# A graph kernel's edge sort in two lists, with deeper loads of its second edge list

## What was changed

The edges are split by column: list A has columns 0 to 1215 (155,648 edges), list B the rest (44,352). Each has its own DRAM buffer, counts, block starts and windows: 202 windows for A, 96 for B. The last of the four ranking chunks is list B's. ScalarE does all counts of B and of `dst` by sums of signs. A's windows are summed at the end of the section with attention, with loads from ScalarE's queue and no z rows beside them; B's are summed in the next section, where GpSimd adds the first z row and VectorE the second. The accumulator now lies in the region XT. The attention loop runs three tiles deep instead of two. The pair loads of the second graph layer have four groups of buffers instead of two, each group waits for the group four before it, and every second group is issued on ScalarE's queue.

```diff
+CA = 1216
+EA = Q * CA
+EB = E - EA
+NWA = -(-((EA + NT * (W1 - 1)) // W1) // 2) * 2
+NWB = -(-((EB + NT * (W1 - 1)) // W1) // 8) * 8
+NW1 = NWA + NWB
...
-    rows_d = nc.dram_tensor("rows_by_src", (E + W1 + Q * EPAD, ED + 1), F32, kind="Internal").ap()
+    rows_a_d = nc.dram_tensor("rows_by_src_a", (EA + W1, ED + 1), F32, kind="Internal").ap()
+    rows_b_d = nc.dram_tensor("rows_by_src_b", (EB + W1 + Q * EPAD, ED + 1), F32, kind="Internal").ap()
...
-        CHUNKS = ((0, 192), (192, 640), (640, 1088), (1088, EC))
+        CHUNKS = ((0, 192), (192, 704), (704, CA), (CA, EC))
...
-                    step("carry", b, dve.tensor_copy(first_src[:, b:b + 1], pqkv[:, b % 4, n - 1:n]))
+                    if carries:
+                        step("carry", b, dve.tensor_copy(first[:, b:b + 1], pqkv[:, b % 4, n - 1:n]))
...
-            for k in range(len(CHUNKS)):
-                rank_chunk(k)
+            for k in range(len(CHUNKS) - 1):
+                rank_chunk(k, first_src)
+            dve.wait_ge(ranked, len(CHUNKS) - 1)
+            sort_dve(dve, ch, src_b_tools, hi_src[:, CA:EC], W1, EB, win1_b[:, NWA:NW1], win1_s[:, NWA:NW1], first_src_b,
+                     (src_b_sums, src_b_summed, 0), win1_base[:, NWA:NW1])
+            rank_chunk(len(CHUNKS) - 1, first_src_b)
             dve.wait_ge(ranked, len(CHUNKS))
-            sort_dve(dve, ch, dst_tools, hi_dst, W2, win2_b, win2_s, first_dst)
+            sort_dve(dve, ch, dst_tools, hi_dst[:], W2, E, win2_b[:], win2_s[:], first_dst, (dst_sums, dst_summed, 0))
...
+            # VectorE, behind attention: list A
+            dve.memset(acc[:], 0.0).then_inc(xt_free, 1)
+            for g in range(NWA + 2):
+                if g < NWA:
+                    dve.wait_ge(a_win_in[g % A_WINS], g // A_WINS * 16 + 16)
+                    dve.scalar_tensor_tensor(out=a_hot(g)..., in0=keys..., scalar=win1_base[:, g:g + 1], in1=iota_f...,
+                                             op0=ALU.subtract, op1=ALU.is_equal).then_inc(a_hot_ready, 1)
+                if g >= 2:
+                    add_window(g - 2, blocks[(g - 2) % 8])
...
+            # ScalarE: its loads
+            for g in range(NWA):
+                if g >= A_WINS:
+                    act.wait_ge(a_summed, g - A_WINS + 1)
+                act.dma_start(a_win(g), rows_a_d[bass.ds(starts[g % 8], W1), :]...).then_inc(a_win_in[g % A_WINS], 16)
...
+            # TensorE: its sums
+            for g in range(NWA):
+                pe.wait_ge(a_hot_ready, g + 1)
+                if g >= 4:
+                    pe.wait_ge(a_added, g - 3)
+                for r in range(R1):
+                    mm = pe.matmul(pqkv[:, g % 4, 0:P], a_win(g)..., a_hot(g)..., start=(r == 0), stop=(r == R1 - 1))
+                mm.then_inc(a_summed, 1)
...
                 pool.tensor_tensor(Rt(t), Rt(t), z_rows[0:P, 2 * u * D:(2 * u + 1) * D], ALU.add).then_inc(z_in_added, 1)
-                pool.wait_ge(z_in_added, t + 1)
-                pool.tensor_tensor(Rt(t), Rt(t), z_rows[0:P, (2 * u + 1) * D:(2 * u + 2) * D], ALU.add).then_inc(z_added, 1)
...
+            # VectorE, list B: hot(g), add(g - 2), and from g = 10 on one z addition in two windows
+                if g >= Z_FROM and (g - Z_FROM) % 2 == 0 and turns < NT:
+                    add_z_out(turns)
+                    turns += 1
...
-    U, RU, PU = 16, 8, 8
-    pw_in = sbuf(s56, "pw_in", [128, U * 4], I32)
+    U, RU, PU, PQ = 16, 8, 8, 4
+    pw_in = sbuf(s56, "pw_in", [128, PQ * PU * 4], I32)
...
-    def load_pairs(sp, i, summed=None):
+    def load_pairs(eng, q, summed=None):
-        start = load_values(sp, win2_s, i * U, U, E)
-        for s in range(U):
-            if summed and s % PU == 0:
-                at(sp, summed, i * U + s + PU - U, passed["sp"])
-            sp.dma_start(pw_in[:, s * 4:(s + 1) * 4], ...).then_inc(pairs_in[s // PU], 16)
+        start = load_values(eng, win2_s, q * PU, PU, E)
+        if q >= PQ:
+            eng.wait_ge(summed, (q - PQ + 1) * PU)
+        for s in range(PU):
+            eng.dma_start(pairs_of(q * PU + s), ...).then_inc(pairs_in[q % PQ], 16)
...
-            for i in range(1, NW2 // U):
-                load_pairs(sp, i, win_summed)
+            for q in range(PQ, NW2 // PU, 2):
+                load_pairs(sp, q, win_summed)
...
+            # ScalarE, between its parts of the tiles
+            for i in range(NW2 // U):
+                if part_of(i) == "tiles":
+                    parts(2 * i)
+                if i and 2 * i + 3 < NW2 // PU:
+                    load_pairs(act, 2 * i + 3, win_summed)
+                if part_of(i) == "tiles":
+                    parts(2 * i + 1)
```

More of the change, by code:

```diff
@@ L203, in count_block @@
                 at(dve, block_counted, b - 1, passed["dve"])
-            dve.tensor_scalar(mask[:, u * EC:(u + 1) * EC], hi[:], iota_f[:, bass.ds(b, 1)], 0.0,
+            dve.tensor_scalar(mask[:, u * EC:u * EC + hi.shape[1]], hi, iota_f[:, bass.ds(b, 1)], 0.0,
                               ALU.is_equal, ALU.add, accum_out=cnt[:, bass.ds(b, 1)]).then_inc(block_counted, 1)
[L207 to L219, removed]
+        sums, signs_summed, sign_from = signs
+        for b in range(sign_from):
+            count_block(b, b % 2)
+        if sign_from:
+            dve.wait_ge(block_counted, sign_from)
+        rest = cnt[:, sign_from:NT]
+        dve.wait_ge(signs_summed, NT + 1 - sign_from)
+        ch.step(dve.tensor_tensor(rest, sums[:, sign_from:NT], sums[:, sign_from + 1:NT + 1], ALU.subtract))
+        ch.step(dve.tensor_scalar(rest, rest, 0.5, None, ALU.mult))
         ch.step(dve.tensor_copy(tot[:], cnt[:]))
@@ L427, in _ @@
             act.wait_ge(hi_ready, 1)
[L429 to L440, removed]
+            for b in range(SIGN_FROM, NT + 1):
+                if b >= SIGN_FROM + 2:
+                    act.wait_ge(signs_summed, b - SIGN_FROM - 1)
+                act.activation(signs[:, b % 2 * EC:b % 2 * EC + CA], hi_src[:, 0:CA], ACT.Sign, bias=above[:, b:b + 1],
+                               accum_out=sign_sums[:, b:b + 1]).then_inc(signs_summed, 1)
         @block.tensor
@@ L445, in _ @@
             pe.matmul(ps[0:1, 3, 0:1], falls[:, 3:4], ones[:, 0:1], start=True, stop=True).then_inc(falls_summed, 1)
[L446 to L464, removed]
+            sort_pe(pe, src_tools, NWA)
     def each_tile(body, n=NT):
@@ L497, in program @@
         neg_kmax = sbuf(ctx, "neg_kmax", [1, D])
[L498 to L502, removed]
+        LAG = 2
+        PLACES = LAG + 1
+        k_exp = sbuf(ctx, "k_exp", [P, PLACES * D])
+        v_one = sbuf(ctx, "v_one", [P, PLACES * 2 * 129])
+        q_sb = sbuf(ctx, "q_sb", [P, PLACES * D])
+        q_m = sbuf(ctx, "q_m", [P, PLACES * HEADS])
+        q_s = sbuf(ctx, "q_s", [P, PLACES * HEADS])
         rsum = sbuf(ctx, "rsum", [128, 2])
@@ L537, in program, with a_win, a_hot @@
         o_ready, o_read, o_normed, r_raised = (sem(s) for s in ("o_ready", "o_read", "o_normed", "r_raised"))
+        RC, A_WINS, A_HOTS = R1 * (ED + 1), 6, 3
+        a_win_in = [sem(f"a_win_in{s}") for s in range(A_WINS)]
+        xt_free, a_hot_ready, a_summed, a_added = (sem(s) for s in ("xt_free", "a_hot_ready", "a_summed", "a_added"))
+        def a_win(g):
+            o = ACC + g % A_WINS * RC
+            return XT[:, o:o + RC]
+        def a_hot(g):
+            return hots[:].bitcast(F32)[:, g % A_HOTS * R1 * P:(g % A_HOTS + 1) * R1 * P]
         block = ctx.enter_context(nc.Block())
@@ L647, in onehots, with rank_chunk @@
                                       hi[:, t * 8:t * 8 + 8].unsqueeze(2).to_broadcast([Q, 8, NT]), ALU.is_equal).then_inc(onehot_ready, 1)
-            def rank_chunk(k):
+            def rank_chunk(k, first):
+                carries = k + 1 < len(CHUNKS) and CHUNKS[k][1] != CA
                 lo, n = CHUNKS[k][0], CHUNKS[k][1] - CHUNKS[k][0]
@@ L760, in q_softmax @@
                 dve.tensor_tensor(s3, s3, qs.unsqueeze(2).to_broadcast([P, HEADS, HD]), ALU.mult).then_inc(qn_ready, 1)
-            each_tile(q_softmax)
+            for t in range(NT):
+                q_below_max(t)
+                if t:
+                    q_share(t - 1)
+            q_share(NT - 1)
             dve.wait_ge(ctx_done, NT)
@@ L828, in store_qt, with exps @@
                 act.copy(XT[:, bass.ds(t * TS, 2 * P)], ptr[:, u, 0:2 * P]).then_inc(qt_stored, 1)
[L830 to L843, removed]
+            def exps(t):
+                w = t % PLACES
+                act.wait_ge(qkv_ready, t + 1)
+                if t >= PLACES:
+                    act.wait_ge(ctx_done, t - PLACES + 1)
+                act.activation(k_exp[:, w * D:(w + 1) * D], pkv[0:P, t % 2, 0:D], ACT.Exp).then_inc(kv_stored, 1)
+                act.copy(v_one[:, w * 258:(w + 1) * 258].rearrange("p (m c) -> p m c", m=2)[:, :, 0:128],
+                         pkv[0:P, t % 2, D:2 * D].rearrange("p (m c) -> p m c", m=2)).then_inc(kv_stored, 1)
+                act.wait_ge(qs_ready, t + 1)
```

(104 more changed lines are left out.)

130 lines of the change are left out of this document (82 added, 48 removed).

## The program it belongs to

```python
def _L0_gnn_ref(...):
    edge_proj = edge_attr @ W_sum + b_sum                      # edge_attr: 200000 x 128
    sum3d = segment_sum(edge_proj, src, num_segments=6250)     # src is in random order
    return x + z_in[in_deg] + z_out[out_deg] + cent_term + vor_term + sum3d

def _L0_mix_ref(x, Wqkv, Wout, gamma):                         # linear attention
    q, k, v = split(x @ Wqkv)
    q = softmax(q, axis=-1) * SCALE; k = softmax(k, axis=tokens)
    out = (q @ (k^T v)) @ Wout
    return layernorm(out) * gamma

def _L1_gnn_ref(x, edge_index, W_l, b_l, W_r, gamma, beta):
    agg = segment_sum(x[src], dst, num_segments=6250)          # dst comes sorted
    mean = agg / maximum(deg, 1)
    out = mean @ W_l.T + b_l + x @ W_r.T
    ...
```

## The kernel as it stood

| | |
|---|---|
| time, median of 3 | 7481.74 us (7465.86 to 7482.01) |
| the profiled execution's own time | 7493.29 us |
| its span | 7491.5 us |
| TensorE matmuls busy | 3736.7 us (50%) |
| VectorE busy | 3453.9 us (46%) |
| ScalarE busy | 616.6 us (8%) |
| GpSimd busy | 3651.4 us (49%) |
| mean granted TensorE clock | 0.888 of full |
| scatter of the edge rows (L621), 1563 indirect DMAs | 1501.5 us busy, 649.6 us idle before them |
| gather of the projected rows (L1582), 1664 indirect DMAs | 1606.4 us busy, 948.5 us idle before them |

### Its profile

One profiled execution on the slowest core, in us unless ns is written; L12 is line 12 of the kernel. 1 busy time (PEld: TensorE's weight loads), 2 busy tenths in 40 slices (PEclk: granted clock), 3 DMA queues, 4 the chain that ended last, 5 costly groups with the idle time before them and its releaser, 6 DMA issues. The chain is left out here.

```text
span 7491.5 us, 59707 instructions
## 1 busy us (share of the span) xinstructions
PE 3736.7 (50%) x16772; PEld 2820.3 (38%) x16772; DVE 3453.9 (46%) x7029; ACT 616.6 (8%) x1453; POOL 3651.4 (49%) x3858
## 2 busy tenths in 40 slices
PE   0000001111114656959989766666565556555796
PEld 0000000000002425759968634333344334434685
DVE  8334431111116996488763355544433333337413
ACT  2000000000000002300032200000000000003232
POOL 2766767666662000048000266666666666650353
PEclk9999999999999999979999977777777776666898
DMA  4333333333330000049800333333333333352124
GB/s 108 94 92 93 94 93 94 96 94 94 93 94 25 0 0 1 1 174 331 266 13 1 80 88 89 90 89 90 88 90 89 88 88 90 89 80 87 41 72 148
DMA packets 576786, 660.88 MB, mean 88 GB/s; under 512 B 213682, under 2 KB 446712, under 8 KB 576274
## 3 DMA queue, kind: packets, MB, share of 16 engines
q0 software_dynamic: 145440, 364.03, 17.0%
q1 hardware_dynamic: 423390, 287.46, 13.7%
q10 hardware_dynamic: 7700, 6.41, 0.3%
HBM read 518.33 MB, written 139.24 MB: 88 GB/s over the span
## 5 line engine op out<-in xcount | busy, mean ns | idle before, releaser
L1582 POOL DMA_INDIRECT rows<-projected_rows,pw_in x1664 | 1606.4, 965 | 948.5 <-issue 481.1
L621 POOL DMA_INDIRECT rows_by_src<-ring,pos_src x1563 | 1501.5, 961 | 649.6 <-issue 647.2
L1823 PE MATMUL pg<-rows,hot 128*125 128x256 f32 x3328 | 1166.5, 500 | 957.8 <-DVE hot L1672 690.9
L1823 PEld LDWEIGHTS pg<-rows,hot 128*125 128x125 f32 x3328 | 753.0, 243 | 1364.8 <-DVE hot L1672 833.4
L860 PE MATMUL phist<-hots 128*100 128x250 bf16 x1568 | 420.2, 423 | 1252.3 <-issue 1024.9
L1597 DVE TENSOR_TENSOR agg<-agg,pg 125x256 f32 x832 | 347.1, 417 | 1450.9 <-remote 906.1
L860 PEld LDWEIGHTS phist<-hots 128*100 128x100 bf16 x1568 | 257.7, 194 | 1415.9 <-issue 1071.3
L642 DVE TENSOR_TENSOR hots<-pctx,lo_src 128x1000 bf16<-128x1000 f32 x196 | 233.7, 1192 | 1020.5 <-issue 651.0
L1099 PE MATMUL pw<-hot,win 128*128 128x125 f32 x3968 | 453.1, 276 | 87.7 <-DVE hot L1043 78.9
L257 PE MATMUL pqkv<-d_cnt,lower 128*128 128x50 f32 x2 | 0.7, 434 | 989.0 <-issue 989.0
L1099 PEld LDWEIGHTS pw<-hot,win 128*128 128x128 f32 x3968 | 447.9, 192 | 93.1 <-DVE hot L1043 79.5
(11 more groups left out here) (425 smaller groups left out, 5809.9 us busy)
## 6 DMA issues: line engine op xcount, KB each, us to landing
win<-rows_by_src SPq DMA_DIRECT2D x248, 516.0 KB
ring<-in_edge_attr SPq DMA_DIRECT2D x142, 704.0 KB
rows<-projected_rows,pw_in POOLq DMA_INDIRECT x1664
rows_by_src<-ring,pos_src POOLq DMA_INDIRECT x1563
pw_in<-pairs_by_dst SPq DMA_DIRECT2D x832, 2.0 KB
XT<-moe_results SPq DMA_DIRECT2D x25, 448.0 KB
e_w<-in_L_ffn_W SPq DMA_DIRECT2D x16, 512.0 KB
R<-in_x SPq DMA_DIRECT2D x1, 5600.0 KB
```

Source lines behind the costliest of these rows:

```text
L621: pool.indirect_dma_start(rows_d, bass.IndirectOffsetOnAxis(ap=pos_src[:, c:c + 1].bitcast(U32), axis=0), ring4[:, n % RINGS, c - n * HC, ...
L1582: pool.indirect_dma_start(rows[:, (2 * (s % RU) + r) * D:(2 * (s % RU) + r + 1) * D], None, proj_d, bass.IndirectOffsetOnAxis(ap=pw_in[:, ...
L1823: mm = pe.matmul(pg[0:P, s % 4, 0:D], hot[:, ((s % 4) * 2 + r) * P:((s % 4) * 2 + r + 1) * P], rows[:, (2 * (s % RU) + r) * D:(2 * (s % RU ...
```

## A guess before measuring

The prediction took GpSimd's scatter, then TensorE in the window sums, then GpSimd's gathers as bounds. Its terms: 7482 + 133 (added windows) - 54 (one-hots, first count, attention) - 315 (pairs) = 7246 us; predicted 7245, range 7130 to 7410.

## Measured

Change in run time: +1.2%.

The change made the kernel slower. After it takes 7562.74 us (median of 6, 7556.82 to 7566.33), before took 7475.73 us in the same comparison (median of 6, 7454.16 to 7489.72): a ratio of 1.0118 with a 95% interval of 1.0101 to 1.0135, or +87 us. The profiled execution after has a span of 7554.0 us at a clock of 0.886 of full.

A forecast was written before the change was run, and what follows sets the result against it.

The forecast's parts named there:

- The added windows: +133: Window sums: two padded lists need 298 windows where one needed 248, so 626 us stand for 493, +133 us.
- Earlier one-hots -39: During the scatter: with VectorE's dst counts and 100 carries removed, one-hots start perhaps 250 us sooner, saving 39 us later.
- shorter first count -10: At the first count: it becomes shorter, saving 10 us.
- attention -5: In attention: the three-tile pipeline saves about 5 us, TensorE being full there.
- The pairs: -315: Gather stage: loads four groups ahead from two queues end most GpSimd pauses, -315 us, leaving near 2170 us of gathers.
- The way named for the other side: Gather stage: pauses are waits for summed windows, VectorE starved by gathers; pairs give 80 us or less, about 7500 us.
- the unexplained 195 us: Gather stage: GpSimd's 195.4 us of waits for a releaser not shown, which the forecast took for late pair loads.

## Afterwards

### Why the prediction was wrong

The prediction was 7245 us (7130 to 7410), with a chance of 0.80 for faster. The kernel took 7562.74 us against 7475.73, a ratio of 1.0118 [1.0101, 1.0135]: slower by 87 us.

**The main cause.** Splitting the edges in two lists, each padded for itself, made 298 windows of 248. Those 50 cost TensorE 1.80 us each, 90 us, in a stretch where it is full (3232 matmuls of list A from 3230.6 to 3593.2 us, each window 16 matmuls). With exactly 50 windows of list A left out the kernel took 7450.32 us, 89 us below the 7539 us estimated for the changed kernel on the chip of that run (1.0118 x 7450.92), and level with the 7450.92 of the kernel before (0.9996 [0.9986, 1.0005]). The gain that was to pay for them, deeper pair loads, is nil: with the pair loads alone changed, the kernel before took 7454.09 us against 7450.92 (1.0002 [0.9992, 1.0013]).

**"The added windows: +133" held.** The sums took 128.9 us more, 591.2 against 462.3. It splits into 90 us for the 50 windows, about 46 for the z rows (list B's 96 windows took 219.2 us with them and 173.5 without), 9 for the changeover from A to B (3593.2 to 3602.6), less the 16 by which the old list, with its z rows, exceeded 1.80 us a window (462.3 - 248 x 1.80). Both absolute figures of the forecast, 626 for the two lists and 493 for the one, were some 30 us too large, which cancelled by luck: the 493 was counted from 3250 us, and the first window matmul came at 3279.5. That the z rows would no longer hide behind B's sums was right: with the z rows left out the kernel took 7503.69 us, some 35 us less than the 7539 estimated for the changed kernel. They paced B by a chain, GpSimd's addition, then VectorE's, which also has the windows' additions in its list, then TensorE's next window; the trace after shows 64.8 us in which VectorE stood and 32.0 in which TensorE did.

**"Earlier one-hots -39, shorter first count -10, attention -5" held as a sum.** The first ranks stood at 115.3 us and not 124.5 (-9). The first matmul on one-hot tiles came at 793.7 us and not 1089.4, some 296 us sooner where 250 was said, and the last at 2689.1 and not 2742.2 us, -53 with the first ranks. Attention gained nothing: from there to the first window's one-hot it took 540.2 us, before 536.0. Together -49 where -54 was said; none of the three was run alone.

**"The pairs: -315" is the step that failed.** It took GpSimd's pauses for late pair loads, which loads further ahead would end. The gather stage lasted 2464.4 us after and 2484.8 before, where 2170 was forecast. The prediction took two rows of GpSimd's idle time, 133.5 us that ended with a pair load and 195.4 us with a releaser that the profile doesn't name, as one cause, and left out a third row of the same view, 69.4 us that ended with TensorE's sums, which spoke for another. After the change the first is gone and the others have grown: the unnamed one to 260.9 us, waits for TensorE's sums from 69.4 to 115.4, 376 us in all against 398. The pauses are waits for TensorE's count of summed windows, by which GpSimd learns of room in the ring of 8. When only the moment was changed at which GpSimd asks for it, per window and not per four windows, the kernel took 7491.04 us, some 48 us less than the 7539 estimated for the changed kernel (1.0054 [1.0037, 1.0070] of the kernel before), and that touches no pair load. The pair load had only been the last of two conditions that came true at nearly the same time; with it taken away, the other ended the same pause. The kernel's code suggests why they came together: before the change the loads of a group's pairs themselves waited for the ninth window before the group to be summed, that is on the same count.

**The way named for the other side was right in its direction and half right in its reason.** It said that the unexplained 195 us are waits for summed windows, with the pairs worth 80 us or less and about 7500 us in the end. They are such waits. But the pairs were worth 0, and the time was 63 us above that 7500. The forecast's own sum without the pair term is 7482 + 133 - 54 = 7561 us, +79, against +87 measured; that it meets 7563 so closely is partly luck, as it starts from 7482 and before took 7475.73. It also said that VectorE is starved by back-to-back gathers. VectorE's instructions are not longer: the additions took 417 ns both beside the gathers and with all gathers left out, the one-hots 470 and 471. The Trainium skill, page "SBUF — State Buffer", section "Who interferes with whom", says that a VectorE instruction with at most one SBUF input, outside the modes that take both ports, does not contend with GpSimd; the window addition, one input of which is in PSUM, agrees with it. Nor does VectorE lack sums: of the some 1400 us for which it stood before additions, 1061 us lie after the matmuls of the awaited sum had ended, one addition in the timeline coming 9.1 us after them. The sums are done, and the count that says so comes late: 318 of its 619 recorded steps more than 1 us after any window's matmuls, against none of 832 with all gathers left out.

**What stays open.** Why TensorE's count arrives so late while gathers stream is not settled; GpSimd's issuing and the gathers' transfers were only left out together. Plain pace is ruled out: with no gathers the 832 windows took 1303 us, 1.57 each, less than the 2.52 that two gathers take. The lower clock is not enough either: TensorE's matmul was 493 ns long and not 390, at a granted clock of 0.70 (5600 to 6200 us) against 1.00, but four matmuls then take 1.97 us, still under 2.52. Nor does it come from rows that land late, since the sums in question had been made. Whether a deeper ring, which would let GpSimd run on through a late count, gives back the 376 us was not tried.

### What to carry to other kernels

When a wait is taken away, ask which other condition of the same instruction comes true next: here a wait credited with 133.5 us hid one that ended at nearly the same time, and removing it was worth nothing (1.0002). A row "remote" is no evidence for the releaser that one has a cure for: give that releaser a chance of its own, and read the other rows of its view (here 69.4 us for TensorE's sums). A wait for an engine does not prove that the engine is late: lay its own instructions beside the waiter's before making it faster. Padding is paid per list: count windows before splitting a sorted list, and multiply by the busy engine's time for one (50 x 1.80 us). Work that hides behind one long list of windows may set the pace of a short one.

### What the runs showed of the hardware that was not expected

- While GpSimd streams gathers, the count by which TensorE reports its sums arrives late and in bunches (318 of 619 recorded steps over 1 us after any window's end, 167 within 0.1 us of the one before); with the gathers left out each of 832 steps comes some 0.015 us after its window. VectorE starts an addition up to 16.0 us after the matmuls of its sum have ended (median 2.2 us, a quarter over 8.5 us), and GpSimd itself resumes 9.5 us after the sum that it waits for (median). With the gathers left out the median of VectorE's start is 0.3 us and the longest 3.0, and VectorE is never idle for more than 0.4 us of it. The kernel before shows the same: 1084 of 1414 us of VectorE's standing before additions came after the sum.
- 832 windows of two gathers, four matmuls, a one-hot and an addition took 1303 us with the gathers left out, and 2464 us with them, though the gathers alone would need 1664 x 1.26 = 2097 us. GpSimd paused 109 times before, 107 after and 114 with the pairs alone, once in 7 to 8 windows, for 3.1 to 3.7 us in the mean, whichever condition was credited with it.
- The granted TensorE clock was higher where TensorE was busier: 0.70 in 5600 to 6200 us with matmuls busy 59% of the stretch, and 1.00 with all gathers left out and matmuls busy 80 to 94% (159.53 and 188.21 of 200 us). The mean over the kernel rose from 0.886 to 0.968. 1.00 is the level of 2.4 GHz; 0.70 is a mean of stretches at that level and at half of it, 1.2 GHz.
- VectorE's one-hot tiles beside the scatter stay at 18 in 187 us after as before, against 118 once the scatter is over, although each instruction is nearly as long as alone (L648: 1199 ns in the median, from 792.0 to 2375.6 us, and 1179 behind it). The time goes between the instructions (1260.3 us idle before L648), not into them.
